# Part of one unit's low key products placed between the two halves of the next unit's high products

## What was changed

The matmuls are the same, and the order on TensorE alone changes. At `at` 0, the first five key tiles of unit n - 1's low pass go between the two halves of unit n's high pass, and at `at` 2 the first two; the rest stays at its old place. At `at` 0 the low pass of the queries and the turn of the maxima change places and two products of the second chunk go behind them. At `at` 2 the turn comes behind the whole second chunk and at `at` 3 behind one more product of it. The order at `at` 1 is the old one.

```diff
@@ -644,11 +644,11 @@
-            def low_keys(u):
+            def low_keys(u, first=0, end=NT):
 
                 k, j = divmod(u, 4)
                 pe.wait_ge(keys_max, u + 1)
-                for t in range(NT):
+                for t in range(first, end):
@@ -794,28 +794,50 @@
             for n in range(UNITS + 3):
                 at = n % 4
 
+
+                between = (5, 0, 2, 0)[at] if n >= 1 else 0
                 if n < UNITS:
                     high_pass(n, 0)
+                if 1 <= n <= UNITS and between:
+                    low_keys(n - 1, 0, between)
+                if n < UNITS:
                     high_pass(n, 1)
                 if n == 0:
                     fold_c(1)
                 chunk(n, 0)
+
                 if at == 1:
                     small_products(n)
                 if 1 <= n <= UNITS:
-                    low_keys(n - 1)
+                    low_keys(n - 1, between)
                 if at != 1:
                     small_products(n)
+                if at == 0:
+
+                    chunk(n, 1, (0,))
+                    if n >= 1:
+                        low_queries(n - 1)
+                    if n < UNITS:
+                        turn_keys_max(n)
+                    chunk(n, 1, (1, 2))
+                if at == 1:
+                    if n < UNITS:
+                        turn_keys_max(n)
+                    chunk(n, 1)
+                    if n <= UNITS:
+                        low_queries(n - 1)
                 if at == 2:
-                    chunk(n, 1, (0, 1))
-                if n < UNITS:
-                    turn_keys_max(n)
-                chunk(n, 1, ((0, 1), (0, 1, 2), (2,), (0, 1, 2))[at])
-
-                if 1 <= n <= UNITS:
-                    low_queries(n - 1)
-                if at == 0:
-                    chunk(n, 1, (2,))
+                    chunk(n, 1)
+                    if n < UNITS:
+                        turn_keys_max(n)
+                        low_queries(n - 1)
+                if at == 3:
+                    chunk(n, 1, (0,))
+                    if n < UNITS:
+                        turn_keys_max(n)
+                    chunk(n, 1, (1, 2))
+                    if n < UNITS:
+                        low_queries(n - 1)
```

## The program it belongs to

```python
xn = _layernorm(x)
Q = einsum('bnd,hdk->bhnk', xn, proj_q)
K = einsum('bmd,dk->bmk', xn, proj_k)
V = einsum('bmd,dv->bmv', xn, proj_v)
weights = softmax(einsum('bhnk,bmk->bhnm', Q, K))
Y = einsum('bhnv,hdv->bnd', einsum('bhnm,bmv->bhnv', weights, V), proj_o)
mid = einsum('amh,ehn->aemn', xn, w1)
ffn = einsum('aemn,enh->amh', mid, w2)
out = x + Y + ffn
```

## Where the time went without the edit

| what | before |
|---|---|
| median of 3 runs | 1665.4 us (1665.28 to 1665.86) |
| the profiled execution, its time / its span | 1664.77 / 1663.0 us |
| TensorE busy | 1646.2 us, 99% of the span |
| ScalarE / VectorE / GpSimd busy | 78% / 74% / 83% |
| granted TensorE clock | full in every slice |
| chain that ended last | 97% TensorE |
| two blocks in steady state (high pass of `at` 0 at 800.70 and at 825.93) | 25.23 us |
| issue of one bias DMA (SyncE) | 0.49 us |

### One profiled run, no edit

One profiled execution on the slowest core, in us unless ns is written; L12 is line 12 of the kernel. 1 busy time (PEld: TensorE's weight loads), 2 busy tenths in 40 slices (PEclk: granted clock), 3 DMA queues, 4 the chain that ended last, 5 costly groups with the idle time before them and its releaser, 6 DMA issues.

```text
span 1663.0 us, 46715 instructions
## 1 busy us (share of the span) xinstructions
PE 1646.2 (99%) x18198; PEld 1158.2 (70%) x18198; DVE 1235.6 (74%) x2608; ACT 1297.1 (78%) x1349; POOL 1386.5 (83%) x1008
## 2 busy tenths in 40 slices
PE   8999999999999999999999999999999999999998
PEld 6667767776776677677677767767677776777776
DVE  6677777777777777777777777777777777777775
ACT  4677777877877787787777778778777877877786
POOL 3688888888888888888888888888888888888876
PEclk9999999999999999999999999999999999999999
DMA  5110000000000000000000000000000000000000
GB/s 156 36 46 8 4 5 4 17 5 4 5 5 16 5 5 4 5 16 4 5 4 17 5 4 5 5 16 5 5 4 5 18 4 5 3 2 15 2 2 14
DMA packets 43784, 20.56 MB, mean 12 GB/s; under 512 B 22832, under 2 KB 41520, under 8 KB 43568
## 3 DMA queue, kind: packets, MB, share of 16 engines
q1 hardware_dynamic: 42528, 17.07, 3.9%
q10 hardware_dynamic: 1040, 0.52, 0.1%
HBM read 9.57 MB, written 4.19 MB: 8 GB/s over the span
## 4 chain that ended last, share of the span: by engine, by line
PE 97%; DVE 1%; ACT 1%; issue 0%; POOL 0%; ACTq 0%; DVEq 0%; POOLq 0%
PE s_ps L642 15%; PE s_ps L662 13%; PE s_ps L652 13%; PE t_ps L695 13%; PE t_ps L697 13%; PE t_ps L699 13%; PE s_ps L526 5%; PE s_ps L528 4%; PE s_ps L527 4%; PE t_ps L678 2%; PE t_ps L730 0%; ACT pr L474 0%; PE s_ps L678 0%; POOL pr_lo L378 0%; DVE key_max L947 0%
## 5 line engine op out<-in xcount | busy, mean ns | idle before, releaser
L378 POOL TENSOR_TENSOR pr_lo<-pr,pr_hi 128x1024 f16<-128x1024 f32 x511 | 1086.7, 2131 | 250.4 <-ACT pr_hi L481 250.4
L474 ACT ACTIVATE pr<-s_ps,boost,scale 128x1024 f32<-128x1024 f32 x512 | 616.9, 1205 | 321.8 <-PE s_ps L662 314.9
L947 DVE TENSOR_REDUCE key_max<-s_ps 128x128 f16<-128x1024 f32 x512 | 627.1, 1225 | 164.2 <-PE s_ps L642 164.2
L481 ACT ACTIVATE pr_hi<-pr 128x1024 f16<-128x1024 f32 x512 | 540.1, 1055 | 12.2
L695 PE MATMUL t_ps<-pr_hi,xn_hi 128*128 128x512 f16 x1016 | 385.1, 379 | 0.4 <-ACT pr L474 0.4
L699 PE MATMUL t_ps<-pr_hi,xn_lo 128*128 128x512 f16 x1016 | 385.1, 379 | 0.0
L697 PE MATMUL t_ps<-pr_lo,xn_hi 128*128 128x512 f16 x1016 | 385.1, 379 | 0.0
L652 PEld LDWEIGHTS s_ps<-g_hi,xT 128*128 128x128 f16 x4096 | 271.6, 98 | 120.2 <-ACT pr L474 0.5
L662 PEld LDWEIGHTS s_ps<-g_lo,xT 128*128 128x128 f16 x4096 | 271.5, 98 | 104.9 <-DMA g_lo<-max_rows 1.3
L642 PE MATMUL s_ps<-g_hi,xT 128*128 128x128 f16 x4096 | 336.9, 220 | 2.5 <-DVE inv_scale L878 1.6
L652 PE MATMUL s_ps<-g_hi,xT 128*128 128x128 f16 x4096 | 312.2, 219 | 0.0
(11 more groups left out here) (134 smaller groups left out, 1363.5 us busy)
## 6 DMA issues: line engine op xcount, KB each, us to landing
g_lo<-max_rows SPq DMA_DIRECT2D x512, 0.2 KB
out_dram<-xacc SPq DMA_DIRECT2D x15, 256.0 KB, 2.3
xacc<-in_L_attn_x_dram SPq DMA_DIRECT2D x25, 128.0 KB, 2.2
w_sb<-in_L_ffn_w_dram SPq DMA_DIRECT2D x1, 2048.0 KB, 9.6
xT<-xn_hi SPq DMA_TRANSPOSE x56, 2.2
xT<-xn_lo SPq DMA_TRANSPOSE x56, 2.2
pr<-in_L_attn_proj_q_dram ACTq DMA_DIRECT2D x1, 512.0 KB, 4.4
xacc<-in_L_attn_x_dram SPq DMA_DIRECT2D x2, 256.0 KB, 4.8
```

The source lines that it names most:

```text
L378: pool.tensor_tensor(pr_lo[:, u % RING, :], pr32[:, u % PR, :], pr_hi[:, u % RING, :], ALU.subtract)\
L474: act.activation(pr32[:, u % PR, :], both_banks(u), ACT.Exp, bias=boost[:, 0:1], scale=scale[:, 0:1])\
L481: act.activation(pr_hi[:, u % RING, :], pr32[:, u % PR, :], ACT.Copy).then_inc(p_hi_ready, 1)
L947: dve.tensor_reduce(key_max[:, u % 2, :], both_banks(u).rearrange("p (t q) -> p q t", q=P), AX_X, ALU.max).then_inc(keys_max, 1)
```

## Expected

TensorE was taken to bound the kernel. Of 0.40 us of stops per block 0.15 would stay, so 0.25 us are won, 32 us over 128 blocks: 1633 us, range 1620 to 1656.

## On the chip

Change in run time: -2.7%.

The changed kernel takes 1619.82 us in the median (1619.07 to 1620.04, 4 runs); the kernel before takes 1665.54 us beside it. The ratio is 0.9725 with a 95% interval of 0.9708 to 0.9741, so 45.7 us are won, 2.7%. That is more than the forecast 32 us, and the time lies just under the stated range of 1620 to 1656 us.

What follows compares the result with a forecast made beforehand.

Steps and rivals of the forecast that it cites:

- TensorE bounds the kernel, the matmuls stay, and only short stops hidden in its busy time can go: On TensorE: matmuls unchanged; only short stops that the page calls busy can go, some 51 us over 128 blocks.
- At most 0.40 us per block: Stops in TensorE's chain: 0.12 at the `at` 0 high pass, 0.06 at `at` 2's, 0.16 projection, 0.06 turn.
- The five and the two key matmuls cover the stops of the high pass: Between high-pass halves: five matmuls (0.28 us) at `at` 0 while the head output is awaited, two (0.11) at `at` 2.
- The projection's stop goes whole, as its exponential comes earlier: Projection's first matmul, 0.38 us against 0.22: scores come 0.45 us earlier in the `at` 0 period, so its stop vanishes.
- The scaled head output comes later and leaves 0.07 us of stop at `at` 0: High pass at `at` 0: output late by the same as the turn at `at` 3, costing another 0.07 us.
- The turn at `at` 3 still stops for about 0.08 us: Turn at `at` 3: the `at` 2 turn comes 0.16 us later, VectorE starts the maximum later, leaving about 0.08 us.
- The bias could come too late, and the time would be about 1675 us: Queries' low pass: if bias takes 2.8 us, two periods per block stop 0.25 to 0.3 us more; slower had chance 0.07.

## Afterwards

### Why the prediction was right in its direction and too high

- "TensorE bounds the kernel, the matmuls stay, and only short stops hidden in its busy time can go": right. The count of matmuls is the same (18198), and span and busy time both fell by 45 us.
- "At most 0.40 us per block": nearly right. It was 0.42, because 1.4 turns per block had a stop of 0.06 and the prediction counted one.
- "The five and the two key matmuls cover the stops of the high pass": right as part of the change, and only there. Placed there alone, with the turns and the query pass at their old places, they make the kernel slower: 1678.6 us against 1665.1 before. The high pass then ends later, the key maximum with it, and the turn waits for it: 0.24 us in the mean at `at` 0 (0.02 before) and 0.07 at `at` 2 (none before).
- "The projection's stop goes whole, as its exponential comes earlier": right. Its first matmul takes 0.22 us instead of 0.38. The scores come earlier in the period of `at` 0 by less than the 0.45 us of the prediction: their last pass starts 2.34 or 2.17 us after the period's start, instead of 2.66 or 2.56 (with and without a feed-forward product), so 0.32 to 0.39 us earlier, and that was enough. With the old order of `at` 0 put back the first matmul takes 0.38 again, and together with a stop at the turn, 0.32 us in half of the blocks and 0.16 in the others, that costs the whole gain: 1670.0 us.
- "The scaled head output comes later and leaves 0.07 us of stop at `at` 0": right in size, but the reason does not hold. The prediction has the output late "by the same" as the turn at `at` 3, which it lets stop for 0.08; but that turn has no stop, and the 0.07 us are there: the second half takes 0.29 us where four matmuls need 0.22. A lateness of 0.08 would also have left nothing, as 0.12 + 0.08 is less than the 0.28 us that five matmuls cover. The output is late because the turn at `at` 3 now stands behind one more product (0.22 us). Added to the old stop of 0.12 that is 0.34 us, which is just the stop when the key matmuls are left out between the halves (1661.4 us); the five of them cover 0.28, which leaves 0.06 to 0.07. With the turn at 3 put back the stop is gone.
- "The turn at `at` 3 still stops for about 0.08 us": this is the step that failed. It does not stop at all; 469 of the 475 turns counted in the changed kernel take 0.06 us, and none the old 0.11 or 0.12. The prediction gives no sum for its 0.08, but says that VectorE starts the maximum later because the turn at `at` 2 comes 0.16 us later. The period of `at` 2 also loses its stop of 0.06, so all that VectorE does behind that turn is 0.22 to 0.23 us later against the next period. Taken whole, this delay gives 0.06 + 0.23 - 0.22 = 0.07 to 0.08 us of stop (the old stop, the delay, and the product that now stands ahead of the turn). In the trace after, however, the maximum (the reduction at 815.29) starts 0.62 us after the period's start (814.67) instead of 0.48 (810.76 after 810.28), only 0.14 later. What is late is the subtraction ahead of it on VectorE, which makes the low half of t, the probabilities times x (`t_lo`). First the chain of work and VectorE's timeline before:

```profile
804.03 0.45 PE s_ps L642 x8
...
810.28 0.45 PE s_ps L642 x8
```

```profile
804.51 1.23 DVE L947 TENSOR_REDUCE key_max<-s_ps 128x128 f16<-128x1024 f32 x1 [0.39 <-PE s_ps L642]
...
810.12 0.65 DVE L976 TENSOR_TENSOR t_lo<-t_ps,t_hi 128x512 f16<-128x512 f32 x1
810.76 1.23 DVE L947 TENSOR_REDUCE key_max<-s_ps 128x128 f16<-128x1024 f32 x1
```

  And the timeline after:

```profile
814.72 0.65 DVE L998 TENSOR_TENSOR t_lo<-t_ps,t_hi 128x512 f16<-128x512 f32 x1
815.29 1.22 DVE L969 TENSOR_REDUCE key_max<-s_ps 128x128 f16<-128x1024 f32 x1
816.56 0.10 PEld L678 LDWEIGHTS t_ps<-ident,key_max 128*128 128x128 f16 x1
816.60 0.22 PE L678 MATMUL t_ps<-ident,key_max 128*128 128x128 f16 x1
```

  The reduction starts at 815.29, while the record of the instruction before it lasts to 815.37. Before, the two records met exactly (t low ended at 810.12 + 0.65 = 810.77, the reduction started at 810.76), and I read that as a wait of one for the other. But 810.76 was also 0.48 us after the start of the high pass, the same distance as at the undisturbed `at` 1 (high pass 804.03, reduction 804.51): the reduction had waited for the high pass. So there was spare time that the sum did not have: 0.08 us of the delay cost nothing. With the turn put back to its old place at `at` 3, the stop was 0.17 us, where the whole delay asks for 0.06 + 0.23 = 0.29, and the kernel took 1633.2 us and not 1648.
- The size of the miss: the leftover of 0.08 and the uncounted 0.02 are 0.10 us per block, 13 us over 128 blocks. That is the whole distance between the forecast 1633 us and the measured 1619.8.
- "The bias could come too late, and the time would be about 1675 us": it hardly did. Between 100 and 1580 us the chain goes over its DMA four times, 2.43 to 2.62 us each, and TensorE stopped there for 0.2 to 0.4 us; a fifth stop is 0.08. The price named for this rival does not follow from its own numbers: two stops of 0.25 to 0.3 us in a block are 64 to 77 us over 128 blocks, which on 1633 us is about 1700.

The main cause of the outcome: every stop of TensorE in the steady state ended at a result of another engine, and the change puts work that was ready ahead of each. This took the stops from 0.42 to 0.07 us per block, 45 of the 45.7 us. The parts need each other: the moved turns and query passes without the key matmuls between the halves win 4 us, and the key matmuls between the halves alone lose 13 us.

### What to carry to other kernels

When an engine runs a fixed order at 99% busy, look at how long each piece of the chain is against the same piece elsewhere: 0.57 against 0.45 us is a stop that no idle time shows, and times 128 it can be worth a reordering. Filler work put ahead of one wait moves the producers of the next one, so follow the period around once with every result's ready time, and move the waiting instructions along with the filler; half of such a change can be worth less than nothing. Where two events lie at the same time in a trace, find out from another period which of them released the third before delaying one of them in a sum.

### What the runs showed of the hardware beyond what was expected

- Successive VectorE instructions without a wait between them overlap in the records by 0.08 us (t low to 815.37, reduction from 815.29; in the kernel before, the transposition at 812.64 lasts to 812.85 and the reciprocal starts at 812.77). The Trainium skill, "Perfetto Trace Analysis", section "DVE / Act Engine Instruction (TENSOR_ADD, Activation, etc)", says that a record ends only when the memory has acknowledged the writes, and that the next instruction may prefetch once the one before has finished executing; the trace agrees. A sum that adds such durations is too long by that overlap at each step.
So the 0.23 of the turn is no measure of the stop: that is read from the start of the matmul before it (0.32 us with the old order at `at` 0, 0.17 us with the turn at `at` 3 put back).
- The bias DMA of 0.2 KB nearly always lands within the time that the changed order leaves it, and now and then not. Chain of the kernel after at one such place:

```profile
326.34 2.53 DMA g_lo<-max_rows
328.88 0.05 issue
328.92 0.62 PE s_ps L662 x8
```

  The prediction took 2.0 us for it, from its longest wait in one short window. SyncE waits for most of these transfers before it issues the next, and that tells how long they take: in the same stretch it waited 384 times, 384.5 us in all, so 1.0 us in the mean behind the issue of 0.49, some 1.5 us together, and 2.0 + 0.49 = 2.5 us at the longest. In the kernel before the longest was 2.2 + 0.49 = 2.7 us, and no matmul stopped for it, as the old order left more time. The slow transfers are not spread at random: in all six traces the 96th and the 172nd of the 512 take 2.5 us or more from their issue. What makes these slower was not tried.
